# The second expert stage starts on tiles that seven batches fill; the last batch's routing steps stand between them

**Profile.** One profiled execution on the slowest core, in us unless ns is written; L12 is line 12 of the kernel. 1 busy time (PEld: TensorE's weight loads), 2 busy tenths in 40 slices (PEclk: granted clock), 3 DMA queues, 4 the chain that ended last, 5 costly groups with the idle time before them and its releaser, 6 DMA issues.

```text
span 1337.9 us, 27112 instructions
## 1 busy us (share of the span) xinstructions
PE 1165.6 (87%) x7476; PEld 884.9 (66%) x7477; DVE 771.8 (58%) x2228; ACT 532.7 (40%) x1015; POOL 416.4 (31%) x328
## 2 busy tenths in 40 slices
PE   5541999999948999999999999999988289999996
PEld 4540999999935445555455555555443289999996
DVE  7773444444434876767777776767841534444443
ACT  2110222222232275666656565566655022222221
POOL 4776444444441010030303021030202324444444
PEclk9999999999978699999999999999989689999998
DMA  7647999999946834453445445453203289998985
GB/s 252 225 144 269 236 229 224 232 224 221 236 81 122 163 50 111 80 134 64 121 66 126 90 86 128 80 132 51 58 17 142 96 233 226 233 228 223 233 221 112
DMA packets 140169, 207.44 MB, mean 155 GB/s; under 512 B 18496, under 2 KB 77888, under 8 KB 139584
## 3 DMA queue, kind: packets, MB, share of 16 engines
q1 hardware_dynamic: 106240, 159.61, 45.5%
q0 software_dynamic: 27456, 36.46, 14.5%
q10 hardware_dynamic: 6400, 10.51, 2.7%
HBM read 140.32 MB, written 68.06 MB: 156 GB/s over the span
## 4 chain that ended last, share of the span: by engine, by line
PE 69%; DVE 9%; issue 7%; POOL 5%; ACT 5%; DMA 4%; ACTq 1%; SPq 0%; POOLq 0%; DVEq 0%
PE ps L603 18%; PE ps L615 14%; PE ps L852 7%; PE ps L888 7%; PE ps L908 7%; PE ps L753 5%; POOL xs_lists L463 4%; DVE mx L877 3%; PE ps L954 2%; ACT probs L895 2%; PE ps L593 2%; PE ps L760 2%; PE ps L366 2%; DMA x_after_ffn<-attn,tidx 2%; ACT scratch L739 1%
## 5 line engine op out<-in xcount | busy, mean ns | idle before, releaser
L877 DVE TENSOR_REDUCE mx<-ps 128x1 f32<-128x512 f32 x512 | 332.9, 684 | 130.5 <-PE ps L852 128.7
L895 ACT ACTIVATE probs<-ps 128x512 f32<-128x512 f32 x512 | 293.1, 602 | 210.2 <-PE ps L888 202.7
L603 PE MATMUL ps<-xT,probs 128*128 128x128 f32 x2304 | 284.9, 277 | 0.0
L603 PEld LDWEIGHTS ps<-xT,probs 128*128 128x128 f32 x2304 | 272.9, 194 | 0.0
L852 PE MATMUL ps<-kst,qst 128*128 128x512 f32 x512 | 255.7, 513 | 8.4 <-DVE mx L877 6.0
L645 DVE SCALAR_TENSOR_TENSOR hidT_l<-ps,hidT_h 128x512 fp32r<-128x512 f32 x144 | 99.6, 692 | 231.6 <-ACT hidT_h L636 231.2
L888 PE MATMUL ps<-qst,kst 128*128 128x512 f32 x512 | 216.5, 426 | 8.4 <-ACT probs L895 6.6
L615 PE MATMUL ps<-w2h,hidT_h 128*128 x576 | 174.3, 303 | 0.1
L636 ACT ACTIVATE hidT_h<-ps 128x512 fp32r<-128x512 f32 x144 | 86.0, 598 | 210.0 <-PE ps L603 210.0
L334 POOL TENSOR_TENSOR rstd<-veps,mhalf 128x4 f32<-128x4 f32 x24 | 24.7, 1028 | 461.1 <-DVE veps L309 461.0
L615 PE MATMUL ps<-w2h,hidT_l 128*128 x576 | 162.8, 283 | 0.0
(11 more groups left out here) (154 smaller groups left out, 1210.7 us busy)
## 6 DMA issues: line engine op xcount, KB each, us to landing
probs<-in_L_ffn_W SPq DMA_DIRECT2D x144, 512.0 KB, 4.4
parts<-xs_lists SPq DMA_DIRECT2D x144, 130.0 KB, 3.7
qst<-qk_parts SPq DMA_DIRECT2D x96, 128.0 KB, 4.4
kst<-qk_parts SPq DMA_DIRECT2D x90, 128.0 KB, 5.6
qk_parts<-parts SPq DMA_DIRECT2D x28, 256.0 KB
qk_parts<-part SPq DMA_DIRECT2D x28, 256.0 KB
x<-in_L_attn_X SPq DMA_DIRECT2D x8, 512.0 KB, 4.2
scratch<-in_L_ffn_W ACTq DMA_DIRECT2D x8, 512.0 KB, 4.5
```

Source lines behind the costliest of these rows:

```text
L603: mm = nc.tensor.matmul(ps[:, 2 + w, j * P:(j + 1) * P], w1_ring[:, (u + 3) % 4, c, j * P:(j + 1) * P], xsT[:, w, c * P:(c + 1) * P], star ...
L877: nc.vector.tensor_reduce(mx[:, U % 2, col:col + 1], ps[:, max_bank(U, s), :], AXX, ALU.max).then_inc(s_red, 1)
L895: nc.scalar.activation(probs[:, (32 * U + s) % PSLOTS, :], ps[:, 4 + s % 2, :], ACT.Exp, scale=LOGIT_SCALE).then_inc(s_exp, 1)
```

**Old kernel.**

- median of three runs: 1345.89 us
- profiled execution, its own time: 1339.72 us
- span of the profile: 1337.9 us
- TensorE busy (matmul): 1165.6 us, 87%
- VectorE, ScalarE, GpSimd busy: 771.8, 532.7, 416.4 us
- share of TensorE in the chain that ended last: 69%
- DMA, mean over the span: 155 GB/s

**Task.**

```python
# x: (8, 512, 256) f32 = 4096 tokens of 256; 16 heads of 16; 8 experts, 256 -> 512 -> 256, top 2
x = x + 0.5 * ffn(layernorm(x), Wg, W1, W2)
x = x + attn(layernorm(x), W_qkv, b_qkv, W_out, b_out)
x = x + 0.5 * ffn(layernorm(x), Wg, W1, W2)

def attn(X, W_qkv, b_qkv, W_out, b_out):
    qkv = (X @ W_qkv + b_qkv).reshape(B, S, 16, 48)
    q, k, v = split(qkv, 3, axis=-1)
    a = softmax(einsum('bqhd,bkhd->bhqk', q, k) / sqrt(16))
    return einsum('bhqk,bkhd->bqhd', a, v).reshape(B, S, 256) @ W_out + b_out

def ffn(x, Wg, W1, W2):                       # xt: the 4096 tokens
    probs = softmax(xt @ Wg)
    topw, topi = top_k(probs, 2)
    topw = topw / sum(topw)
    combine = sum(one_hot(topi, 8) * topw[..., None], axis=1)
    h = relu(einsum('nd,edf->enf', xt, W1))
    y = einsum('enf,efd->end', h, W2)
    return einsum('ne,end->nd', combine, y)
```

**Modification.** Seven batches give 7 x 512 x 2 rows, and at most 7 of the 56 tiles that these would fill can be lost to lists that end inside a tile, so 49 full tiles are certain. The second expert stage now makes two tables. The first (`r1_whole`), made in the last attention unit from the totals of seven batches, holds 49 full tiles; the second (`r1_rest`), made from all eight, holds the other 22. The first 24 steps of the tile loop are unrolled, and the last batch's steps stand between them on every engine (`..._between`): transposing and projecting at steps 1 to 5, normalising and logits at 5 to 9, routing at 10 to 13, eight sends at tiles 12 to 15, the second table at 15 to 17, padding at 22. W2's low part comes back in two halves in the last two units, and the buffers of rows, W1 and y in this stage lie elsewhere. Both expert stages now have 71 tiles in place of 72.

```diff
+    NT = 2 * T + E - 1
+    TILES = -(-NT // 4) * 4
...
+    WHOLE = 2 * TPB * (B - 1) - (E - 1)
...
-        w2l = kst[:, 0:2].rearrange("p u g s -> p (u g s)").rearrange("p (e c d) -> p e c d", e=E, c=FC)
+        w2l = kst[:, 1:3].rearrange("p u g s -> p (u g s)").rearrange("p (e c d) -> p e c d", e=E, c=FC)
...
-        w1_ring = probs_flat[:, 0:4 * DC * F].rearrange("p (r c f) -> p r c f", r=4, c=DC)
+        w1_ring = [probs_flat[:, n * DC * F:(n + 1) * DC * F].rearrange("p (c f) -> p c f", c=DC) for n in (4, 5, 0, 1)]
...
+        r0.phases = [Phase("r0_all", B, 0, TILES, False, (2, 0), (attn_flat, osb_flat))]
+        r1.phases = [Phase("r1_whole", B - 1, 0, WHOLE, True, (7, 2 * G4), (x_spare, xn_flat[:, 2 * D:])),
+                     Phase("r1_rest", B, WHOLE, TILES, False, (4, 2 * G4), (x_spare, xn_flat[:, 2 * D:]))]
...
+        def pe_total(eng, r, ph):
+            eng.wait_ge(r.cum, TPB * ph.batches)
+            eng.wait_ge(r.slot, NSLOT * ph.batches)
+            bank, at = ph.total_at
+            nc.tensor.matmul(ps[:, bank, at:at + E], ones[:], cum[:, TPB, :], start=True, stop=True).then_inc(ph.total, 1)
...
+        def dve_tile_counts(eng, r, ph):
             def step(ins):
-                ins.then_inc(r.t, 1)
-                n[0] += 1
-                eng.wait_ge(r.t, n[0])
-            eng.wait_ge(r.total, 1)
-            step(nc.vector.tensor_copy(cnt[:], ps[:, 2, 0:E]))
-            nc.vector.tensor_tensor(pad[:], cnt[:], e_base[:], ALU.add).then_inc(r.pad_ready, 1)
-            step(nc.vector.tensor_scalar(cnt_i[:], cnt[:], float(P - 1), None, ALU.add))
+                table_step(eng, r, ins)
+            bank, at = ph.total_at
+            eng.wait_ge(ph.total, 1)
+            step(nc.vector.tensor_copy(cnt[:], ps[:, bank, at:at + E]))
+            if ph.whole:
+                step(nc.vector.tensor_copy(cnt_i[:], cnt[:]))
+            else:
+                nc.vector.tensor_tensor(pad[:], cnt[:], e_base[:], ALU.add).then_inc(r.pad_ready, 1)
+                step(nc.vector.tensor_scalar(cnt_i[:], cnt[:], float(P - 1), None, ALU.add))
             step(nc.vector.tensor_scalar(cnt_i[:], cnt_i[:], 7, None, ALU.arith_shift_right))
             step(nc.vector.tensor_copy(nt[:], cnt_i[:]))
-            step(nc.vector.tensor_tensor_scan(ends[:], nt[:], zero8[:], 0.0, ALU.add, ALU.add))
+            if ph.first:
+                step(nc.vector.tensor_tensor(nt[:], nt[:], used[:], ALU.subtract))
+            step(nc.vector.tensor_tensor_scan(ends[:], nt[:], zero8[:], float(ph.first), ALU.add, ALU.add))
             step(nc.vector.tensor_tensor(start128[:], ends[:], nt[:], ALU.subtract))
+            if ph.whole:
+                step(nc.vector.tensor_scalar(used[:], start128[:], -1.0, float(ph.last), ALU.mult, ALU.add))
+                step(nc.vector.scalar_tensor_tensor(used[:], used[:], 0.0, nt[:], ALU.max, ALU.min))
             step(nc.vector.tensor_scalar(start128[:], start128[:], float(P), None, ALU.mult))
...
+        def all_added(eng, q):
+            for w, add in enumerate(q.add):
+                eng.wait_ge(add, 16 * ((NT + 1 - w) // 2) + 16)
+        HOOKED = 24
         def expert_engines(q, r):
-            STEPS = TILES + 4
-            def steps(eng, body):
-                for i in range(8):
+            STEPS = NT + 4
+            xsT, ysb = q.xsT, q.ysb_rows
+            early, late = r.phases[0], r.phases[-1]
+            split = early is not late
+            def steps(eng, body, between=None):
+                first = HOOKED if split else 8
+                for i in range(first):
+                    if between is not None:
+                        between(eng, i)
                     body(i, i % 4)
-                with eng.Fori(2, TILES // 4) as it:
+                if between is not None:
+                    between(eng, first)
+                with eng.Fori(first // 4, NT // 4) as it:
                     for u in range(4):
                         body(it * 4 + u, u)
-                for i in range(TILES, STEPS):
+                for i in range(NT // 4 * 4, STEPS):
                     body(i, i % 4)
             def live(i, k):
-                return not isinstance(i, int) or 0 <= i - k < TILES
+                return not isinstance(i, int) or 0 <= i - k < NT
             def ge(eng, s, v):
                 if not isinstance(v, int) or v > 0:
...
                     return 16 * ((i - back) // 4 + 1)
                 return (i - u) * 4 + 16 * ((u - back) // 4 + 1)
-            def sp(eng):
-                pads(eng, r, range(0, E // 2))
...
+            def all_rows_sent(eng):
                 eng.wait_ge(r.pad, 16 * E)
                 for b in (B - 2, B - 1):
                     all_sent(eng, r, b)
-                eng.wait_ge(r.tabs, 1)
+                eng.wait_ge(late.tabs, 1)
+            def sp(eng, between=None):
+                if split:
+                    for b in (B - 3, B - 2):
+                        all_sent(eng, r, b)
+                    eng.wait_ge(early.tabs, 1)
+                else:
+                    pads(eng, r, range(0, E // 2))
+                    all_rows_sent(eng)
                 def body(i, u):
                     if live(i, 0):
...
                         row = eng.value_load(row_tab[0:1, ds(i, 1)], min_val=0, max_val=SPARE)
                         eng.dma_start(xs[:, u, :], xs_dram[ds(row, P), :]).then_inc(q.ld[u], 16)
                         ge(eng, q.h, i - 3)
+                        if split and isinstance(i, int) and i < 3:
+                            eng.wait_ge(s_pv, 8 * NU - (2 if i < 2 else 0))
                         apart(eng)
                         e = eng.value_load(exp_tab[0:1, ds(i, 1)], min_val=0, max_val=E - 1)
-                        eng.dma_start(w1_ring[:, u], w1_rows[ds(e, 1)].rearrange("a p c f -> p (a c) f")
+                        eng.dma_start(w1_ring[u], w1_rows[ds(e, 1)].rearrange("a p c f -> p (a c) f")
                                       ).then_inc(q.w1[u], 16)
-                steps(eng, body)
-            def pe(eng):
-                eng.wait_ge(r.tabs, 1)
+                steps(eng, body, between)
...
+                for j in range(NT):
+                    if between is not None:
+                        between(eng, j)
+                    if split and j == late.first:
+                        eng.wait_ge(late.done, 1)
+                        eng.wait_ge(s_res, 16 * B)
...
+                if U == NU - 1 and s == 12:
+                    pe_total(eng, r1, r1.phases[0])
...
+                if U == NU - 1 and s == 25:
+                    eng.wait_ge(s_res, 16 * (B - 2))
+                    dve_tables(eng, r1, r1.phases[0])
...
+            if U >= NU - 2:
+                n = U - (NU - 2)
+                half = slice(n * E // 2, (n + 1) * E // 2)
+                eng.wait_ge(s_sc, 32 * U)
+                eng.dma_start(w2l[:, half].bitcast(F32), w2l_dram[:, half]).then_inc(s_w2back[n], 16)
         UNITS = range(-1, NU)
+        LATE_T, LATE_A = 5, 4
         def pe_last(eng):
             for m in (6, 7):
                 pe_pv(eng, NU - 1, m)
-            eng.wait_ge(s_at, 2 * NU - 1)
-            pe_heads(eng, 2 * NU - 1, A_BANK)
-            eng.wait_ge(r1.slot, NSLOT * (B - 2) + 6)
-            pe_attnT(eng, B - 1, 0, T_BANK)
-            pe_attnT(eng, B - 1, 1, A_BANK)
-            for i in range(TPB):
-                pe_project(eng, B - 1, i, (T_BANK, A_BANK)[i // 2])
             eng.wait_ge(s_red, 32 * NU)
             eng.wait_ge(s_mev, NU)
-            pe_norm(eng, r1.norm, B - 1, xn_p)
-            eng.wait_ge(s_x2, 2 * B)
-            pe_logits(eng, r1, B - 1)
-            pe_ranks(eng, r1, B - 1)
-        def act_last(eng):
-            act_heads(eng, 2 * NU - 1)
-            act_attnT(eng, B - 1, 0, T_BANK)
-            act_norm(eng, r1.norm, B - 1)
-            act_route(eng, r1, B - 1)
-        def dve_last(eng):
-            dve_normalise(eng, 2 * NU - 1, A_BANK)
-            eng.wait_ge(s_ptr, 2 * B)
-            nc.vector.tensor_copy(osb[:, 1, :], ps[:, A_BANK, :]).then_inc(s_pev1, 1)
-            for j in range(2):
-                dve_project(eng, B - 1, j, (T_BANK, A_BANK)[j])
-            dve_norm(eng, r1.norm, B - 1, xn_p, lambda: eng.wait_ge(s_part, STORES * NU))
-            dve_norm_copy(eng, r1.norm, B - 1)
-            for stage in (dve_top2, dve_onehots, dve_counts):
-                stage(eng, r1, B - 1)
-            dve_weights(eng, r1, B - 1, xn_p)
-            dve_slots(eng, r1, B - 1)
+        def sp_between(eng, i):
+            if i == 9:
+                sp_result(eng, B - 1)
+            if i == HOOKED - 2:
+                pads(eng, r1, range(0, E // 2))
+            if i == HOOKED:
+                e1[5](eng)
+        def pe_between(eng, i):
+            if i == 1:
+                eng.wait_ge(s_exp, 32 * NU)
+                pe_heads(eng, 2 * NU - 1, LATE_A)
+            if i == 2:
+                eng.wait_ge(s_at, 2 * NU)
```

(239 more changed lines are left out.)

40 lines of the change are left out of this document (16 added, 24 removed).

**Predicted.** The prediction took TensorE to bound the tile stages, with a serial chain of 46.7 us between attention and the second stage. Gains of 46 + 7 us less 10 + 6 us gave 37 us: from 1345.9 to 1309 us, range 1296 to 1322.

**Effect.** Change in run time: -1.6%.

The changed kernel took 1321.4 us (median of four runs, 1318.14 to 1323.59) against 1343.55 us (1340.74 to 1346.37): ratio 0.9835, interval 0.9808 to 0.9863, so about 22 us faster.

What follows compares the result with a forecast made beforehand.

Steps and rivals of the forecast that it cites:

- The start of the tiles: Between attention and second expert stage: tiles start about 1 us behind attention's last product at 1029.4 us, 46 us gained.
- One tile less in each stage, 7 us: Both expert stages: one tile fewer in each, 2 x 3.4 = 7 us gained.
- TensorE's moved work, 10 us: Last batch's TensorE work, now between tiles of the second stage: estimated at 10 us given back at full clock.
- Stalls of the first 24 tiles, 6 us: Second stage's first 24 tiles: sends, padding, result transfers and VectorE's inserted steps delay tiles, 6 us given back.
- The step that failed: Second expert stage behind its first 24 tiles: the prediction's sum has no term for any loss there.
- TensorE being busy in all of a steady stretch (25.00 of 25 us): Tile stages: TensorE bounds them, with one tile every 3.43 us.
- GpSimd's busy share (10.87 of 25 us): Steady stretch of tiles: GpSimd busy 10.87 of 25 us, cited beside a DMA share of 0.91 for the 6 us stalls.
- 53 us gained and 16 given back: Whole kernel: 46 and 7 us gained, 10 us moved work and 6 us stalls given back, 37 us net.
- The two costs that had been foreseen: Second stage: TensorE's moved work, 10 us, and stalls among the first 24 tiles, 6 us.
- The fear that each of the first 24 tiles would take 5.7 us: In-order engines waiting at inserted steps and for transfers: 55 us given back, about 1358 us; slower by over 0.5%: chance 0.02.

**Why the prediction was right on the gain and short on what was given back.**

**Main cause of the outcome.** The change gains because the last batch's serial chain (projection, normalising, routing, sends, tables) no longer stands between attention and the second expert stage: the second tile is transposed at 1029.84 us in place of 1076.03 us, 46.2 us earlier. Of these 46.2 us and the 3.4 us of the tile that the second stage has less, 31.3 us are given back inside the stage and its tail, and 18.3 us are left in the two profiles, 22 us in the medians. The largest thing given back is one that the diff nowhere names: two tables make twice as many changes of expert, and at each GpSimd's addition of a tile to the result waits until the one before it has landed. It cost about 16 us (12.0 between tiles 57 and 70, 3.9 in the tail). With only such ordering waits added at the changed kernel's 16 tiles, the kernel before took 1363.3 us against 1345.15 us, and its own tiles 57 to 70 took 56.8 us in place of 44.7; with a first table of 24 tiles in place of 49, and so long runs of one expert at the end, the changed kernel fell from 1321.4 to 1311.91 us.

**The start of the tiles: right.** The forecast was that tiles start about 1 us behind the last product of attention, 46 us gained. The second tile now starts 1.2 us behind it in place of 46.7, a gain of 45.5 us; the other 0.7 us of the 46.2 is attention ending earlier. (The prediction took the second tile's row for the first tile's. The first had started 3.4 us earlier, at 1072.7 us, and now starts even ahead of the last copy of attention, at 1028.5 us.)

**One tile less in each stage, 7 us: half seen.** The second stage saved its 3.4 us. In the first stage the last tile starts 1.2 us earlier and attention ends only 0.7 us earlier; that execution began its tiles 1.5 us late and lost 0.3 to 0.5 us at two tiles. No run separated that tile from the spread of the runs.

**TensorE's moved work, 10 us: a little too high.** The inserted groups in the chain (copied heads 0.6, transposed attention 0.9, projection twice 1.73, normalised rows 1.1, logits 1.7 us, ranks 0.2) make 8.0 us at full clock. There is also a wait of 1.2 us for normalised rows. But the copied heads stand ahead of tile 1, and the kernel before was itself slow at tiles 1 and 2 (3.9 and 4.2 us in place of 3.44), so tiles 1 to 21 lost 6.7 us in all.

**Stalls of the first 24 tiles, 6 us: too low, and wrong in kind.** It was put down to a full DMA queue and to sends beside additions. What the trace shows is mainly an order: SyncE, which loads three tiles ahead, waited 7.4 us for transfers that pad the lists, of which ScalarE issued four only at its own step 22 (1109.5 to 1113.9 us); the last landed 6.42 us after its issue. TensorE idled 3.9 us, and its granted clock was 0.68 from 1118 to 1128 us: the 16 matmuls behind the pause took 3.41 us, at full clock 1.79. TensorE had waited 1.7 us for rows two tiles earlier too: SyncE issued that load at 1107.95 us, right behind its own padding transfers. Tiles 21 to 25 lost 8.7 us in all. With ScalarE's padding at step 18 they took 15.9 us in place of 22.4; but most of that gain was lost again behind the additions (tiles 25 to 70: 171.0 us in place of 166.7). The tiles beside the sends, from 1085 to 1107 us, lost 0.5 us in all.

**The step that failed: that nothing behind the first 24 tiles would change.** The sum had no term there. It rested on TensorE being busy in all of a steady stretch (25.00 of 25 us). But GpSimd was already close in the kernel before: two overlapping additions took 1.86 us to the second issue and about 5 us to land, together just the 6.88 us of two tiles, and pairs came every 6.85 us (1134.96 and 1141.81 us). An addition that can't overlap costs a whole landing: from tile 49 on pairs came every 8.4 to 8.7 us (1234.93, 1243.29, 1251.97, 1260.37), four buffers absorbed that for a while, and from tile 57 on TensorE waited. The prediction looked at GpSimd's busy share (10.87 of 25 us) as if the rest were free; it was waiting for additions to land. The Trainium skill, "DMA: Bandwidth & Descriptors", section "Rules for kernel authors", says that an accumulating DMA reads its destination and writes it later, and that the earlier DMA's semaphore must be waited for; that is why these waits can't just be dropped. No run here shows a lost addition, as every kernel kept them.

**The total.** 53 us gained and 16 given back made 37 us and 1309 us; 1321.4 lies just inside the upper end of the range of 1296 to 1322, so the range held with little to spare. The two profiles differ by 18.3 us. Of the 18.7 us that these fall short of the forecast 37, 15.9 are the changes of expert and 3.4 are gain that was not seen, mostly the first stage's tile. The two costs that had been foreseen came to 15.4 us against 16, one too high and the other too low; that their sum fits is luck. With a first table of 24 tiles and the padding at step 18, the kernel took 1308.34 us, close to the forecast, but that is another kernel. The fear that each of the first 24 tiles would take 5.7 us didn't come true: they took 3.9 us on average.

**What to carry to other kernels.**

When a list is worked through in two passes to start earlier, count what is paid at each switch from one group to the next, not only the tiles; here a first pass just long enough to cover the moved steps (24 tiles) was better than the longest one that the data guarantee (49). An engine at 43% busy can be the next limit if the rest of its time is waiting for its own transfers: work out how long a group of transfers in flight together takes from its first issue to its last landing, and compare that, per transfer, with the time of a tile (here 1.86 + 5.0 us for two, 3.43 us each, against 3.44 us). And when work of one engine is put at a numbered step, look at how far ahead the engine that waits for it runs: by its waits in the code SyncE may come to its step 24 while TensorE is at step 21. Here it came there at about 1112.4 us, 0.9 us before ScalarE issued the last of the transfers of its step 22, and the rest of the 7.4 us was their landing. Last, a wait that is taken away ahead of a second limit may give little: the padding's 6.5 us at tiles 21 to 25 mostly came back as waits behind the additions.

**What was not expected of the hardware.**

- An indirect addition of 128 rows of 1 KB held GpSimd for 1.56 us and landed 3.9 to 6.3 us after issue (median 5.0 us, kernel before, 1130 to 1240 us); two in flight just kept pace with tiles of 3.44 us, and an ordered one was issued 5.3 to 6.9 us behind the one before it (changed kernel, tiles 13 to 67).
- The additions set the pace while the DMA share was falling: 0.74 in the slow end of the stage, 0.93 in the same tiles of the kernel before.
- A pause of 3.9 us in TensorE cost about 2.6 us more in the tile behind it (6.02 us against 3.44), at a mean granted clock of 0.68 from 1118 to 1128 us.
